# Graph attention with residual and layer norm on one core: TensorE's order by half macro, peaks turned in a unit's bank, a different split of the masking, and a new order of the tail

**Profile.** The page is one execution under the profiler, slowest core; times in us unless marked ns, Lnnn a source line. Parts: engine busy times, 40 slices in busy tenths (PEclk is TensorE's granted clock), DMA queues, the critical chain, the costliest instruction groups (busy, mean ns, idle before and its releaser), DMA issues.

```text
span 64.3 us, 1812 instructions
## 1 busy us (share of the span) xinstructions
PE 53.0 (82%) x705; PEld 35.5 (55%) x705; DVE 31.7 (49%) x117; ACT 31.2 (49%) x59; POOL 30.9 (48%) x35
## 2 busy tenths in 40 slices
PE   2999798990999999999999999999599993683400
PEld 0328533360856597597597597597496771531200
DVE  3203359690045781781781781781704127369530
ACT  0364409339096585595545544544643192903010
POOL 5400000007028999679679679689679960000000
PEclk9999999999999999999999999999999999985555
DMA  0898599930000000000000000000000000000401
GB/s 0 155 382 276 134 329 388 338 118 4 0 10 0 0 5 0 0 10 0 0 0 10 0 0 0 0 10 0 0 0 10 5 0 0 0 0 10 122 0 41
DMA packets 3736, 3.79 MB, mean 59 GB/s; under 512 B 272, under 2 KB 3088, under 8 KB 3728
## 3 DMA queue, kind: packets, MB, share of 16 engines
q1 hardware_dynamic: 3152, 3.02, 14.6%
q10 hardware_dynamic: 576, 0.66, 3.8%
HBM read 3.41 MB, written 0.26 MB: 57 GB/s over the span
## 4 chain that ended last, share of the span: by engine, by line
PE 81%; DVE 7%; ACT 5%; issue 2%; ACTq 0%
PE ps_s L515 20%; PE ps_u L480 18%; PE ps_o L535 11%; PE ps_u L464 6%; PE ps_s L470 4%; PE ps_s L504 4%; PE ps_o L489 3%; PE ps_s L473 3%; PE ps_u L515 2%; DVE stats L429 2%; PE ps_s L566 2%; PE ps_s L613 2%; DVE res L423 2%; PE ps_s L535 2%; ACT mask_t L259 1%
## 5 line engine op out<-in xcount | busy, mean ns | idle before, releaser
L224 POOL TENSOR_TENSOR probs<-probs,adj_t_sb 128x512 int32<-128x512 int32 x21 | 26.4, 1275 | 8.4 <-ACT probs L264 7.7
L376 DVE CUSTOM_DVE_ANT_0 masked<-ps_u,mask_max 128x512 bf16<-128x512 f32 x32 | 20.3, 688 | 11.9 <-PE ps_u L480 7.8
L264 ACT ACTIVATE probs<-ps_s 128x512 f32<-128x512 f32 x28 | 15.2, 595 | 10.3 <-PE ps_s L515 10.3
L515 PE MATMUL ps_s<-qs,k_sb 32*128 32x128 f32 x224 | 16.2, 282 | 0.8 <-ACT probs L264 0.8
L515 PEld LDWEIGHTS ps_s<-qs,k_sb 32*128 32x128 f32 x224 | 13.8, 186 | 5.4 <-issue 5.4
L480 PE MATMUL ps_u<-k_sb,q_sb 32*128 32x512 f32 x64 | 15.8, 619 | 0.6 <-ACT q_sb L277 0.4
L535 PE MATMUL ps_o<-probs,v_ones 128*32 128x128 f32 x224 | 7.6, 276 | 0.0
L215 POOL TENSOR_TENSOR v_ones<-v_sb,bv_sb 128x512 f32<-128x512 f32 x1 | 1.3, 1262 | 12.4 <-ACT v_sb L289 12.4
L480 PEld LDWEIGHTS ps_u<-k_sb,q_sb 32*128 32x128 f32 x64 | 4.6, 184 | 2.9 <-issue 1.4
L535 PEld LDWEIGHTS ps_o<-probs,v_ones 128*32 128x32 f32 x224 | 5.7, 109 | 0.8
L382 DVE TENSOR_TENSOR qs<-ps_o,q_sb 128x128 f32<-128x128 f32 x8 | 2.3, 291 | 7.3 <-PE ps_o L489 7.2
(11 more groups left out here) (73 smaller groups left out, 47.4 us busy)
## 6 DMA issues: line engine op xcount, KB each, us to landing
adj_sb<-adj SPq DMA_DIRECT2D x4, 256.0 KB, 8.8
adj_t_sb<-adj_t SPq DMA_DIRECT2D x2, 512.0 KB, 9.2
kin_sb<-kin ACTq DMA_DIRECT2D x1, 322.0 KB, 3.9
x_sb<-x SPq DMA_DIRECT2D x1, 256.0 KB, 8.5
qin_sb<-qin SPq DMA_DIRECT2D x1, 193.0 KB, 3.7
qin_sb<-qin ACTq DMA_DIRECT2D x1, 192.0 KB, 5.6
vin_sb<-vin SPq DMA_DIRECT2D x1, 128.0 KB, 4.7
out<-y_sb SPq DMA_DIRECT2D x1, 128.0 KB, 1.9
```

What stands on the lines that cost most here:

```text
L224: nc.gpsimd.tensor_tensor(p, p, adj_t_sb[:, :, tile(m // 2)], ALU.mult).then_inc(pool_masked, 1)
L264: nc.scalar.activation(probs[:, m, g, :, :], score_bank(m, g)[:].rearrange("p (t b) -> p t b", t=NT), ACT.Exp, scale=SCALE).then_inc(exped, 1)
L376: nc.vector.tensor_tensor_reduce(masked[:, g, :], ps_u[g][:], mask_max[:, m // 2, :], 1.0, FLOOR, ALU.add, ALU.max, peak[:, m % 2, at:at + ...
L515: last = nc.tensor.matmul(score_bank(m, g)[:, tile(t)], k_sb[strip(g), q, tile(t)], qs[strip(g), m, :], start=by_pool(m, g), stop=True, sk ...
```

**Starting point.**

| what | number |
|---|---|
| timed runs, median (lowest to highest) | 67.05 us (66.07 to 68.03), 2 runs |
| the profiled execution: its own time | 66.13 us |
| the profiled execution: its span | 64.3 us |
| PE, matmuls | 53.0 us, 82% of the span |
| DVE | 31.7 us, 49% |
| ACT | 31.2 us, 49% |
| POOL | 30.9 us, 48% |
| chain that ended last | PE 81%, DVE 7%, ACT 5%, issue 2% |
| first mask matmul of the scores | starts at 16.17 us, after 1.62 us of waiting for ACT's mask_t |
| scores of the last macro | the last 32 matmuls start at 50.14 us and end at 51.31 us |
| last values matmuls | start at 55.55 us |
| last piece of the result ready | 61.96 us |

**Computes.**

```python
q = (x @ Wq.T + bq).reshape(512, 8, 16)
k = ((h_neigh + E[1]) @ Wk.T + bk).reshape(512, 8, 16)
v = ((h_neigh + E[1]) @ Wv.T + bv).reshape(512, 8, 16)
scores = einsum('bhd,nhd->bhn', q, k) / 4
scores = where(adj == 0, -1e9, scores)
attn = where(adj == 0, 0, softmax(scores, axis=-1))
out = einsum('bhn,nhd->bhd', attn, v).reshape(512, 128) @ Wo.T + bo
y = layernorm(x + out, eps=1e-5)       # no gain, no bias
```

**Patch.** TensorE's loop takes the values of a macro in two halves, each behind one pair of score heads, and the turn of the peaks moves ahead of them. Peaks are turned into the bank of unit 3 (for the last macro, in two pairs, into the banks of units 0 and 2), and the shift of VectorE stands after the first unit of the next macro. The multiplication by GpSimd covers 19 heads instead of 21: all four of macro 0, three of macros 1 to 4, two of macro 5, one of macro 6. The mask for the matmuls is made by quarters. At the start, the rest of q is projected ahead of v, and the first scores stand ahead of v's projection. In the tail, the scores of the last macro stand ahead of the values of macros 5 to 7; the copies of the last three sums and the copies back all go to VectorE, in a new order; the table for the square root is loaded by a dummy activation right after the last exponential. Lines left out below are marked with "...".

```diff
--- before.py
+++ after.py
@@ -41,7 +41,7 @@
...
-POOL_HEADS = [[1, 2, 3] if m < LASTM else [] for m in range(MACROS)]
+POOL_HEADS = [[0, 1, 2, 3], [1, 2, 3], [1, 2, 3], [1, 2, 3], [1, 2, 3], [1, 3], [1], []]
@@ -69,7 +69,7 @@
...
         ps_o = psum("ps_o", [P, 512])
-        o_sum, o_turn = ps_o[:, 0:P], ps_o[:, P:2 * P]
+        o_sum = ps_o[:, 0:P]
@@ -155,6 +155,10 @@
...
+        def turned_peaks(m, pair):
+
+            return ps_u[3 if m < LASTM else 2 * pair][:, 0:P]
+
         def sum_of(m):
@@ -241,6 +245,7 @@
...
             nc.scalar.activation(one[:], zeros[:, 0:1], ACT.Exp).then_inc(tables_loaded, 1)
+            act.wait_ge(tables_loaded, 1)
@@ -253,10 +258,9 @@
...
-            def mask_for_scores(half):
-                act.wait_ge(adj_t_in[half], 16)
-                bs = slice(2 * P * half, 2 * P * (half + 1))
-                nc.scalar.activation(mask_t[:, :, bs], adj_t_sb[:, :, bs], ACT.Copy, bias=-BIG,
+            def mask_for_scores(i):
+                act.wait_ge(adj_t_in[i // 2], 16)
+                nc.scalar.activation(mask_t[:, :, tile(i)], adj_t_sb[:, :, tile(i)], ACT.Copy, bias=-BIG,
                                      scale=BIG).then_inc(mask_t_ready, 1)
@@ -266,7 +270,6 @@
...
                 act.wait_ge(summed, m + 1)
-                act.wait_ge(shifted, min(m + 3, MACROS))
                 nc.scalar.activation(o_sb[:, m, :], sum_of(m), ACT.Identity, bias=guard[:]).then_inc(o_copied, 1)
@@ -284,39 +287,34 @@
...
                                  bias=q_bias(0)).then_inc(q_act, 1)
+            act.wait_ge(q_proj, 4)
+            nc.scalar.activation(q_sb[:, 1, P:BT], ps_s[1][:, 0:BT - P], ACT.Identity,
+                                 bias=q_bias(1)).then_inc(q_act, 1)
             mask_for_max(1)
-            act.wait_ge(v_proj, 1)
-            nc.scalar.activation(v_sb[:], ps_s[1][:].rearrange("p (t d) -> p t d", t=NT), ACT.Copy).then_inc(v_copied, 1)
-            act.wait_ge(q_proj, 4)
-            nc.scalar.activation(q_sb[:, 1, P:BT], ps_s[2][:, 0:BT - P], ACT.Identity,
-                                 bias=q_bias(1)).then_inc(q_act, 1)
-            mask_for_scores(0)
             exp(0, 0)
             exp(0, 1)
-            mask_for_max(2)
+            act.wait_ge(v_proj, 1)
+            nc.scalar.activation(v_sb[:], ps_s[2][:].rearrange("p (t d) -> p t d", t=NT), ACT.Copy).then_inc(v_copied, 1)
+            mask_for_scores(0)
...
                 exp(p - 2, 3)
+                exp(p - 1, 0)
+                exp(p - 1, 1)
                 if p >= 3:
                     copy_o(p - 3)
-                exp(p - 1, 0)
-                exp(p - 1, 1)
-                if p == 2:
-                    mask_for_max(3)
-                if p == 3:
-                    mask_for_scores(1)
+                if p in (2, 4):
+                    mask_for_max(p // 2 + 1)
+                if p in (2, 4, 5):
+                    mask_for_scores(1 if p == 2 else p - 2)
             exp(LASTM - 1, 2)
             exp(LASTM - 1, 3)
-            copy_o(LASTM - 2)
             for g in range(QUAD):
                 exp(LASTM, g)
-
-            def copy_back(part):
-                act.wait_ge(back_turned, part + 1)
-                nc.scalar.activation(o_back[:, tiles_of(part), :],
-                                     back_bank[part].rearrange("p (i b) -> p i b", b=P), ACT.Copy).then_inc(back_ready, 1)
+            act.wait_ge(eps_ready, 1)
+            nc.scalar.activation(one[:], eps[:], ACT.Sqrt).then_inc(tables_loaded, 1)
@@ -325,9 +323,7 @@
...
             deviation(0)
-            copy_back(1)
             deviation(1)
-            copy_back(2)
             deviation(2)
@@ -379,19 +375,25 @@
...
                 dve.wait_ge(peak_turned, m + 1)
-                nc.vector.tensor_tensor(qs[:, m, :], o_turn, q_sb[:, m % 2, tile(m // 2)], ALU.add).then_inc(shifted, 1)
+                nc.vector.tensor_tensor(qs[:, m, :], turned_peaks(m, 0), q_sb[:, m % 2, tile(m // 2)],
+                                        ALU.add).then_inc(shifted, 1)
+
+            def shift_last(pair):
+                dve.wait_ge(peak_turned, LASTM + 1 + pair)
+                rows = slice(2 * STRIP * pair, 2 * STRIP * (pair + 1))
+                nc.vector.tensor_tensor(qs[rows, LASTM, :], turned_peaks(LASTM, pair)[rows, :],
+                                        q_sb[rows, LASTM % 2, tile(LASTM // 2)], ALU.add).then_inc(shifted, 1)
...
                 unit_max(m, 0)
+                if m:
+                    shift(m - 1)
                 unit_max(m, 1)
-                if m >= 2:
-                    shift(m - 1)
                 unit_max(m, 2)
+                if m == LASTM:
+                    shift_last(0)
                 unit_max(m, 3)
-                if m == 0:
-                    pass
-                if m == 1:
-                    shift(0)
+            shift_last(1)
@@ -413,6 +415,7 @@
...
                 dve.wait_ge(guard_ready, QUAD)
+                dve.wait_ge(o_copied, m)
                 dve.wait_ge(summed, m + 1)
@@ -440,17 +443,19 @@
...
-            shift(LASTM)
+            copy_o(LASTM - 2)
             normalise(0)
             copy_back(0)
+            copy_o(LASTM - 1)
+            normalise(1)
             residual(0)
             moments(0)
-            copy_o(LASTM - 1)
-            normalise(1)
             copy_o(LASTM)
+            copy_back(1)
+            normalise(2)
             residual(1)
             moments(1)
-            normalise(2)
+            copy_back(2)
             finish(0)
@@ -477,36 +482,39 @@
...
                         pe.wait_ge(unit_maxed[g], m)
+                        if g == 3:
+                            pe.wait_ge(shifted, m)
                     nc.tensor.matmul(ps_u[g][:], q_sb[strip(g), q, tile(i)], k_sb[strip(g), q, :],
...
-            def turn_peaks(m):
-                for g in range(QUAD):
+            def turn_peaks(m, heads=range(QUAD)):
+                for g in heads:
                     pe.wait_ge(unit_maxed[g], m + 1)
-                if m:
-                    pe.wait_ge(shifted, m)
-                for g in range(QUAD):
-                    last = nc.tensor.matmul(o_turn[strip(g), :], peak[:, m % 2, strip(g)], ident32[:],
-                                            start=True, stop=True)
+                if m < LASTM:
+                    pe.wait_ge(unit_maxed[3], m + 1)
+                for g in heads:
+                    last = nc.tensor.matmul(turned_peaks(m, heads[0] // 2)[strip(g), :], peak[:, m % 2, strip(g)],
+                                            ident32[:], start=True, stop=True)
                 last.then_inc(peak_turned, 1)
...
                     pe.wait_ge(unit_maxed[g], MACROS)
+                    pe.wait_ge(shifted, MACROS + g // 2)
                 elif sn >= 3:
...
                     bank_free(m, g)
-                    pe.wait_ge(mask_t_ready, m // 4 + 1)
+                    pe.wait_ge(mask_t_ready, m // 2 + 1)
                     nc.tensor.matmul(score_bank(m, g)[:], ident[:], mask_t[:, :, tile(m // 2)],
...
                 q = m % 2
-                pe.wait_ge(shifted, m + 1)
+                pe.wait_ge(shifted, m + 1 + (m == LASTM))
                 for g in heads:
@@ -518,23 +526,22 @@
...
-            def values(m):
+            def values(m, tiles=range(NT)):
                 q = m % 2
-                if m < LASTM - 1:
+                if tiles[0] == 0:
                     if m:
-                        pe.wait_ge(o_copied, m)
-                        pe.wait_ge(shifted, m + 2)
-                else:
-                    pe.wait_ge(exped, QUAD * LASTM)
-                    pe.wait_ge(o_copied, LASTM - 1)
-                pe.wait_ge(exped, QUAD * (m + 1))
-                if POOL_HEADS[m]:
-                    pe.wait_ge(pool_masked, pool_done(m))
-                for t in range(NT):
+                        pe.wait_ge(o_copied, m if m < LASTM - 1 else LASTM - 1)
+                    if m == LASTM - 1:
+                        pe.wait_ge(exped, QUAD * LASTM)
+                    pe.wait_ge(exped, QUAD * (m + 1))
+                    if POOL_HEADS[m]:
+                        pe.wait_ge(pool_masked, pool_done(m))
+                for t in tiles:
                     for g in range(QUAD):
...
                                                 probs[:, m, g, t, :], start=(t == 0), stop=(t == NT - 1))
-                last.then_inc(summed, 1)
+                if tiles[-1] == NT - 1:
+                    last.then_inc(summed, 1)
@@ -555,34 +562,42 @@
...
             pe.wait_ge(q_act, 2)
-            units(1, range(QUAD))
+            units(1, [0, 1])
             pe.wait_ge(consts_ready, 2)
-            pe.wait_ge(bias_ready, 2)
             turn_peaks(0)
+            pe.wait_ge(q_act, 3)
+            project_q(1, ps_s[1][:, 0:BT - P], slice(P, BT))
+            units(1, [2, 3])
+            pe.wait_ge(q_act, 4)
+            scores(0, [0, 1])
             pe.wait_ge(vin_in, 16)
```

(39 more changed lines are left out.)

**Predicted.** TensorE was taken to bound the loop without idle time. Four steps give 2.4 us, 3.0 with the start, the tail even: 66.1 less 3.0 is 63.1, taken as 63.3 us, range 61.6 to 65.4.

**After the run.** The edit saved 5.2% of the run time.

| | before | after |
|---|---|---|
| timed runs, median (lowest to highest) | 65.87 us (65.54 to 70.9), 10 runs | 62.52 us (62.05 to 64.28), 11 runs |
| ratio to before, 95% interval | | 0.9481 (0.9445 to 0.9518) |
| profiled execution: time, span | 66.13, 64.3 us | 61.84, 59.9 us |
| PE / DVE / ACT / POOL busy | 53.0 / 31.7 / 31.2 / 30.9 us | 50.5 / 32.9 / 30.0 / 28.2 us |
| first values matmul starts | 23.51 us | 22.51 us |

The account below looks back on a forecast made before the run.

Parts of the forecast that it names:

- The loop: TensorE's loop: units 0 and 1 overlap scores 2 and 3; each step 4.2 us instead of 4.8, four steps give 2.4 us.
- values and masks now fill the waits: End of the loop: two more mask matmuls come there, but masks and values fill waits; no size given.
- The start: Before the first values: first scores 2.9 us earlier, but values wait for GpSimd until about 22.9 us, 0.6 us gained.
- The tail: After the loop: removed waits against a later copy of the last sum; even to 1 us better or worse.
- the removed wait of 1.73 us for o_norm: Tail: the 1.73 us in which PE waits for o_norm go.
- the table load: Tail: the load of the square root's table between working instructions goes; no size of its own.
- VectorE's late copy of the last sum: Tail: the copy stands behind residual and moments of part 0, which wait for a late projection; no size given.
- The other side: GpSimd lags from macro 0, VectorE's order delays last sums, saved 3 us return: about 66.5 us; slower given 0.06.

**Why the prediction was right, and where its terms were off.**

The forecast was 63.3 us within 61.6 to 65.4, measured were 62.52 us (65.87 before), and the mechanism in the loop was the one that was argued. The main cause of the gain is in TensorE's loop: half of the values ahead of units 0 and 1 covers the exponential that frees a score bank, so that these units and scores 2 and 3 run side by side. The pair went from 1.93 to 1.50 us and the step from 4.80 to 4.29 us; with all values ahead again, the pair took 2.07 us, the step 4.73 us and the kernel 0.971 of before instead of 0.948, 1.5 us more. By the two traces, the gain is 2.36 us in the loop's five steps (24.02 to 21.66 us), 0.65 us in the tail behind them (14.43 to 13.78 us), and 0.38 us between the first units and the first values (16.03 to 15.65 us): 3.4 us, as the medians have it. The two spans differ by 4.4 us, since 0.6 us ahead of the first units and 0.4 us behind the last piece come on top.

That the total came so near is partly luck. The forecast added up 2.4 us for the loop, 0.6 for the start and nothing for the tail; measured were 2.36, 0.38 and 0.65 us, and the loop's figure is right only because a step too few was counted at a gain too large.

**The loop: right mechanism, the gain of a step a fifth too large.** The prediction took 0.6 us from each of four steps (4.2 us), 2.4 us in all; it was 0.5 us (4.29) and 1.85 us in those four, since the first of them, behind the wait for GpSimd, took 4.50 us. The fifth step, for which it counted nothing, gave 0.51 us more: there the kernel before had waited 0.8 us for an exponential, and, as the prediction did say, values and masks now fill the waits. Units 0 and 1 with scores 2 and 3 were said to overlap as fully as the other pair. They didn't: the scores' weight load still comes 0.38 us behind the units' (25.46 against 25.08), just behind the end of an exponential of 0.60 us that had started at 24.75, while half of the values takes 0.57 us. With all of the values in that place the same pair took 1.11 us. Not foreseen were 0.22 us less in the other pair, whose scores no longer wait for the shift, and 0.14 us more for the turn. With all values ahead again and the turn in its new place, the step was only 0.07 us shorter than before.

Why the halves and not the whole: with all values behind scores 0 and 1, the first pair gained 0.4 us, the second lost 0.3 to 0.75 us to the shift on VectorE, and the kernel took 63.23 us (0.955, not clearly apart from 0.948). A half in each place covers both waits in good part, one for ScalarE and one for VectorE.

That scores and units of other strips can run together is in line with the Trainium skill, TensorEngine Tiling (Array Packing), Key Properties: different tiles of the array load weights and multiply in parallel. The trace agrees: two units take 0.86 us and the scores of two heads 1.16 us one behind the other, and 1.10 us together once nothing holds either back.

**The start: right about GpSimd, and so a small gain.** The prediction let the first values wait for GpSimd until about 22.9 us; they started at 22.51 behind a wait of 0.79 us. It counted 0.6 us as gained. Counted from the span's start it was 1.0 us, but 0.62 us of that lies ahead of the first units, in projections that both kernels have; from there it is 0.38 us. This small number hides two large ones. Giving head 0 of macro 0 to GpSimd alone, in the kernel before, shortened the stretch to the first values by 1.34 us, since no scores wait for mask_t any more (the kernel took 0.959 of before, 1.2 us better than that stretch explains). Putting q and the first scores ahead of v took it back: with v first again in the changed kernel, that stretch fell from 15.65 to 14.15 us and the kernel to 0.919 (0.898 to 0.941, from two executions). GpSimd needs v before it can begin, and began 1.9 us earlier. With the mask matmul of macro 0 put back on top of that, the stretch was 15.58 us again and the kernel at 0.944. So both hold: without the mask matmul the start is shorter, and the reordering of q and v, of the parts undone, is the one that made the kernel slower.

**The tail: called even, and by the traces even but for the clock.** The prediction weighed the removed wait of 1.73 us for o_norm and the table load against VectorE's late copy of the last sum, and called it even to 1 us either way. Both effects are in the trace: the wait is gone, and the last sum, ready at 50.92 us, is copied at 52.69. The tail took 13.78 instead of 14.43 us. Nearly all of that goes with TensorE's clock, which no term of the sum held. Before, the granted clock was 0.67 between 57 and 58 us and 0.50 after it, that is 1.2 of 2.4 GHz, and the last turn and projection took 0.47 and 0.80 us; after, it stayed full until behind 55 us and they took 0.33 and 0.49. The kernel before with only macro 0's mask changed has the old tail and kept its full clock through it: there the tail took 13.88 us. So the new order is worth 0.10 us by the traces and the clock 0.55. With the old tail put back into the changed kernel the tail took 15.12 us, with the clock at 0.50 from just before 53 us on, and the last 32 values matmuls 1.46 instead of 1.01 us; timed, that kernel was 1.3 us slower than the changed one (0.967, interval 0.955 to 0.979). The Trainium skill, TensorE: Matmul & The Clock Gate, What's actually happening, says that the gate passes either half or all of the clock. The rows show these two levels, 0.50 and 1.00; 0.67 is a stretch in which it changed.

**Left open.** Whether the new order keeps the clock up, or the clock fell by chance: the old tail has a gap of 2.0 us with 0.24 to 0.30 us of TensorE's work in three traces, and the clock fell 0.8 us behind it in one, some 2 us behind it in the next and not before TensorE's work was over in the third. Nor do the timed runs settle what the clock costs. Beside the experiments the kernel before took 65.69 to 65.89 us in executions with a mean granted clock of 0.978 to 0.980 and 65.82 to 66.19 us with 0.938 to 0.947, and the changed kernel with the old tail took 63.77 us with 0.952 and 63.99 us with 0.93. The last transfer's end also came 0.4 us sooner after the last piece of the result (1.95 instead of 2.34 us), and the first units 0.6 us sooner; no run explains either. The smaller share of GpSimd in macros 5 and 6, the mask by quarters and the early load of the square root's table were not tried alone.

The other side, that GpSimd falls behind and the saved time comes back as waits, did not come about: its stretches between macros have pauses again from 30 us on, 0.37 and 0.50 us long. VectorE's order did delay the last sum, by 1.8 us, but the tail as a whole lost nothing by it.

**What to carry to other kernels.**

Where two groups of matmuls could run side by side on different strips of the array, look at the wait that starts the second group, not at the first group's length: work that is free of that wait, and as long as it, goes in front of both. Divide the filler by the waits there are; putting all of it before one uncovers the other. When the mask or another elementwise step is moved to an idle engine, check what else that engine must have first, and bring that forward in the same change; here that was worth 1.5 us of the start. And before a stretch is called the tail, see where the loop's last step ends: 0.5 of the 1.2 us that seemed to be the tail's were that step's.

**What the runs showed that was not expected.**

- TensorE's granted clock fell from 1.00 to 0.50 in the tail at different points behind the same work: just before 53 us in the changed kernel with the old tail, where 32 values matmuls then took 1.46 us, not 1.01, and it stayed at 0.50 to the end of the span, over 8 us; near 57.3 us in the kernel before; and not before 58 us in that kernel with macro 0's mask changed. The old tail took 15.12, 14.43 and 13.88 us in the three.
- Two orders of the same matmuls at the start: units 2 and 3 and the first scores took 1.20 us side by side, and 1.83 us when the scores had to wait for q's copy.
- The first units, behind the same projections in all kernels, started between 6.86 and 7.65 us from one profiled execution to the next, a spread larger than one of the terms that were to be measured. Stretches had to be counted from the first units on.
